# Expert loop of a graph and mixture kernel: the first weight matrix read at its home instead of from a fixed copy

## Chip, cores and metric

One core of a Trainium2 chip runs the whole program. The metric is device time in microseconds (us) of one execution; lower is better.

## What is computed

The input x is 2500 rows of 256 numbers. Three parts follow each other; only the last matters for the change.

- A graph network of three layers over 42,500 edges, and a linear attention block with its own small feed-forward part, are added to x.
- Each row of the sum is normalised. A softmax over eight experts picks the two best for each row. For an expert e the row is scaled by the expert's gain and bias, multiplied by a first matrix (256 x 1024), passed through gelu, and multiplied by a second matrix (1024 x 256):

```
xe = xn[None, :, :] * ln_g[:, None, :] + ln_b[:, None, :]
h = jax.nn.gelu(jnp.einsum('end,edh->enh', xe, W1) + b1[:, None, :], approximate=False)
y = jnp.einsum('enh,ehd->end', h, W2) + b2[:, None, :]
out = (weights[:, :, None] * sel).sum(axis=1)
```

The reference computes all experts for all rows; the kernel computes only the two that a row has chosen.

## The kernel before

**Up to the expert loop.** The engines run hand-written instruction streams that meet at barriers and semaphores; nothing is scheduled by a tool, so each engine works in the order of the code. Every number in a product is kept as two half-precision parts, high and low. The helper `three` (lines L1137 to L1139) therefore issues three matmuls for one product: high weights with high data, high with low, low with high. The weights of all eight experts are split this way into one large buffer, `mem`, 16,384 bytes a partition and expert: first matrix high, first matrix low, second matrix high, second matrix low. The size of one expert in elements is `EWN`, and `W1_HI`, `W1_LO`, `W2_HI`, `W2_LO` are offsets inside it.

**The blocks.** The 5000 pairs of a row and its expert are sorted into blocks of 128 rows of one expert each. `blk_e` holds each block's expert number, which is known only when the program runs. 44 blocks (`NB_MAIN`) always run; up to three more would run behind an `If`.

**The expert loop.** Five engines pass a block b along, in one of two sets of buffers (u = b mod 2):

- GpSimd gathers the block's 128 rows by an indirect DMA (L475), four blocks ahead.
- TensorE turns the block (`turn`, two fp32 transposes, L1390).
- VectorE applies the expert's gain and bias and splits the result (`widen`, L899, L902, L904). It also copies the expert's first matrix, high and low, 4096 elements a partition, to the fixed buffer `w1_now` (`fetch`, L910).
- TensorE multiplies by the first matrix (`hidden`): 8 column pieces by 2 row pieces by three = 48 matmuls of 128 columns. The matrix is the stationary side, the block the moving side.
- ScalarE applies gelu in eight pieces (L1117) and rounds to the high part (L1122); VectorE makes the low part (`low`, L914).
- TensorE multiplies by the second matrix (`outward`): 8 pieces by three = 24 matmuls of 256 columns. Here the second matrix is the moving side and is already read at its home in `mem`, at an address worked out from the expert. The expert number is loaded from `blk_e` to a register ahead of it (L1405).
- VectorE adds the bias (`result`, L921), and GpSimd scatters the rows (L480).

The loop body on TensorE holds two blocks: turn(b+2), hidden(b+1), outward(b), and the same once more. It runs 21 times; one hidden stands ahead of it, and one hidden and two outwards behind it. What sets the order is this list, and on VectorE the list fetch, widen, low, result. `hidden` waits for the copy (`e_w1`), for the widened block (`e_xe`) and for the gelu two blocks before (`e_gelu`).

Of the kernel before, what the change touches and what calls it, by code (L numbers as in the profile page):

```python
# [10 lines left out]
F32, F16 = mybir.dt.float32, mybir.dt.float16  # L11
I32, U32 = mybir.dt.int32, mybir.dt.uint32

P = 128
N = 2500
D = 256
KD = D // P
# [26 lines left out]
NE = 8  # L44
H = 1024
# [31 lines left out]
def build(nc, I, out):  # L77
    ctx = contextlib.ExitStack()
    with ctx:
        ctx.enter_context(nc.allow_non_contiguous_dma(reason="small parameter rows"))  # L80
        TOP = 211968
        mem = ctx.enter_context(nc.sbuf_tensor("mem", [P, TOP // 2], F16))
        view = split_memory(mem)
        ps = ctx.enter_context(nc.psum_tensor("ps", [P, 8, 512], F32))
# [3 lines left out]
        def S(name):  # L88
            if name not in names:
                names[name] = ctx.enter_context(nc.semaphore(name))  # L90
            return names[name]
# [17 lines left out]
        WR_B = ACC_B + NT * D * 4  # L109
# [17 lines left out]
        C_B = RC_B + 15360  # L127
# [97 lines left out]
        W1_HI, W1_LO, W2_HI, W2_LO = (i * 2048 for i in range(4))  # L225
        EWN = EW // 2
# [35 lines left out]
        blk_e = small([NB], I32)  # L262
# [10 lines left out]
        hf = view(WR_B + 3072, [2, KH, P], F32)  # L273
        h_hi, h_lo = view(WR_B + 11264, [2, KH, P], F16), view(WR_B + 15360, [2, KH, P], F16)
        x_in, y_out = view(WR_B + 19456, [2, D], F32), view(WR_B + 21504, [2, D], F32)
        w1_now = view(WR_B + 23552, [2, 2, KD, H], F16)
        assert WR_B + 23552 + 16384 <= C_B
        y1, y2 = view(0, [NT, D], F32), view(NT * D * 4, [NT, D], F32)

        PHASES1 = 3  # L280
# [226 lines left out]
        def _(v):  # L507
# [43 lines left out]
            for q, (t0, t1) in enumerate(X_PARTS):  # L551
                last = q == len(X_PARTS) - 1
                v.wait_ge(S(f"x_in{q}"), 32 if last else 16)
                for t in range(t0, t1 + last):
                    ins = v.bn_stats(st6[:, t, :], acc[:, t, :])
            step(ins)
            for t in range(NT):
                ins = v.bn_aggr(mv[:, t, :], st6[:, t, :])
# [5 lines left out]
            for t in range(NT):  # L564
                ins = v.tensor_scalar(xn[:, t, :], acc[:, t, :], mv[:, t, 0:1], rstd[:, t:t + 1], ALU.subtract, ALU.mult)
            ins.then_inc(S("xn"), 1)

            for i, (hi, lo, raw) in enumerate(HALF_LIST[:-1]):
                v.wait_ge(S("w_hi"), i + 1)
                ins = v.scalar_tensor_tensor(lo, raw, WS, hi, ALU.mult, ALU.subtract)  # L570
            ins.then_inc(S("w_lo"), 1)

            for i in range(2 * NC):
                k, c = divmod(i, NC)
# [35 lines left out]
            for G in range(KD):  # L610
                v.tensor_copy(wqT[:, G, 0:D], ps[:, 1, G * D:(G + 1) * D])
                ins = v.tensor_copy(wqT[:, G, D:D + 1], cols[:, 104 + G:105 + G])
# [20 lines left out]
            for b in range(NT // 4):  # L633
# [4 lines left out]
                for t in range(4):  # L638
                    ins = v.scalar_tensor_tensor(kv_z[:, t], ps[:, t, :], 1.0 / WS, bias_kv, ALU.mult, ALU.add)
# [9 lines left out]
                for z0, n0, w in ((0, 0, D), (D, D, P), (D + P, D + P + 1, P)):  # L649
                    ins = v.tensor_tensor(kv_n[:, :, n0:n0 + w].rearrange("p t (s c) -> p t s c", c=HC), kv_z[:, :, z0:z0 + w].rearrange("p t (s c) -> p t s c", c=HC),  # L650
                                          kst2[:, :, z0 // HC:(z0 + w) // HC].rearrange("p t (s o) -> p t s o", o=1).to_broadcast([P, 4, w // HC, HC]), ALU.mult)
# [5 lines left out]
            for G in range(KD):  # L657
                v.tensor_copy(sk[:, G:G + 1], ps[:, 4 + G, P:P + 1])
                ins = v.tensor_tensor(kvt[:, G].rearrange("p (a c) -> p a c", c=HC), ps[:, 4 + G, 0:P].rearrange("p (a c) -> p a c", c=HC),
                                      gbkv[:, 2:3, :].to_broadcast([P, 4, HC]), ALU.mult)  # L660
# [9 lines left out]
            for G in range(KD):  # L670
                v.tensor_copy(retb[:, G:G + 1], ps[:, 2 + G, D:D + 1])
                ins = v.tensor_copy(mT[:, G, :], ps[:, 2 + G, 0:D + 1])
# [134 lines left out]
            for t in range(NT):  # L807
                ins = v.max(mx[:, t, :], logit[:, t, :])
# [94 lines left out]
                v.wait_ge(S("e_xw"), b + 1)  # L903
                v.tensor_tensor(xe_lo[:, u], xe, xe_hi[:, u], ALU.subtract).then_inc(S("e_xe"), 1)  # L904

            def fetch(b, u):

                e = v.value_load(blk_e[0:1, bass.ds(b, 1)], min_val=0, max_val=NE - 1)
                v.wait_ge(S("e_h"), b + 1)
                v.tensor_copy(w1_now[:, u].rearrange("p s k h -> p (s k h)"), mem[:, bass.ds(e * EWN + W1_HI, 2 * KD * H)]).then_inc(S("e_w1"), 1)  # L910

            def low(b, u):
                v.wait_ge(S("e_hi"), b + 1)
                v.tensor_tensor(h_lo[:, u], hf[:, u], h_hi[:, u], ALU.subtract).then_inc(S("e_lo"), 1)  # L914
# [7 lines left out]

            v.wait_ge(S("b2_in"), 16)
            widen(0, 0)
            fetch(0, 0)
            widen(1, 1)
            fetch(1, 1)
            low(0, 0)

            def two_blocks(bb, stores):  # L930
                fetch(2 * bb + 2, 0)
                widen(2 * bb + 2, 0)
                low(2 * bb + 1, 1)
                result(2 * bb, stores, 0)
                fetch(2 * bb + 3, 1)
                widen(2 * bb + 3, 1)
                low(2 * bb + 2, 0)
                result(2 * bb + 1, stores, 1)
# [6 lines left out]
            result(NB_MAIN - 1, NPAIR - 1, 1)  # L945
            with v.If(blocks(v) > NB_MAIN):
                for b in range(NB_MAIN, NB):
                    fetch(b, b % 2)
                    widen(b, b % 2)
                    low(b, b % 2)  # L950
                    result(b, b // 2, b % 2)
# [182 lines left out]
        def _(pe):  # L1134
            def three(out_, w_hi, w_lo, x_hi, x_lo, first, last):

                pe.matmul(out_, w_hi, x_hi, start=first, stop=False)  # L1137
                pe.matmul(out_, w_hi, x_lo, start=False, stop=False)  # L1138
                return pe.matmul(out_, w_lo, x_hi, start=False, stop=last)  # L1139
# [251 lines left out]
                ins.then_inc(S("e_turned"), 1)  # L1391

            def hidden(b, u):
                pe.wait_ge(S("e_w1"), b + 1)
                pe.wait_ge(S("e_xe"), b + 3)
                pe.wait_ge(S("e_gelu"), b + 1)
                for j in range(KH):
                    for k in range(KD):
                        js = slice(j * P, (j + 1) * P)
                        ins = three(ps[:, 2 * u + j // 4, (j % 4) * P:(j % 4 + 1) * P], w1_now[:, u, 0, k, js], w1_now[:, u, 1, k, js],  # L1400
                                    xe_hi[:, u, k], xe_lo[:, u, k], k == 0, k == KD - 1)
                ins.then_inc(S("e_h"), 1)

# [59 lines left out]
```

## Time and profile before

| | us |
|---|---|
| median of 3 runs | 1024.41 |
| lowest, highest | 1024.38, 1025.52 |
| the profiled execution's own time | 1025.2 |
| its span in the profile | 1023.4 |
| expert loop on TensorE, first hidden to last outward | 725.7 to 982 |

Times in the profile count from the start of its span. A digit in a line of 40 slices is the share of a slice in tenths, and each slice is 25.6 us long. PE is TensorE's matmuls, PEld its weight loads; an engine's name with a q behind it (PEldq) is that engine's sequencer. Matmuls are pipelined: a new one starts before the last has ended, so what one costs is the distance between two starts, not its duration. A name in square brackets behind a row is what the engine had waited for.

### The profile page before, as it was taken

The numbers are of one execution on the slowest core, as the hardware profiler recorded it, in microseconds if no ns is written. First come the engines' busy times: TensorE is split into PE (matmuls) and PEld (weight loads), VectorE is DVE, ScalarE is ACT, GpSimd is POOL, SyncE is SP. The second block draws the span as 40 slices with busy tenths as digits, with TensorE's granted clock in tenths as the row PEclk, the third lists the DMA queues.
The fourth block names the chain that finished last, engine by engine and source line by source line (L and its number), as shares of the span: only waits on it lengthen the run. The fifth ranks groups of instructions, "written<-read, shape, count | busy, mean of one in ns | idle before, by whom it ended". The sixth has DMA issues, their size and how long they took to land. (4 is left out here: it accounts for less than half of the span.)

```text
span 1023.4 us, 19733 instructions
## 1 busy us (share of the span) xinstructions
PE 836.2 (82%) x6563; PEld 549.6 (54%) x6564; DVE 587.8 (57%) x1082; ACT 354.1 (35%) x798; POOL 207.5 (20%) x205
## 2 busy tenths in 40 slices
PE   0357667698899999999999999582599999999920
PEld 0234445354344444444444445481599999999920
DVE  7977986555474224222151235878467777777706
ACT  0434644723120112101021123290255656555510
POOL 6104333000000010001000111100244444444310
PEclk9977776999899999999999999855699999999965
DMA  9000000000000000000000332741111111111108
GB/s 290 12 1 1 1 1 1 1 1 2 1 1 0 0 1 1 1 0 0 1 0 2 119 126 83 264 167 42 27 47 46 46 46 51 41 51 43 39 25 293
DMA packets 35194, 47.90 MB, mean 47 GB/s; under 512 B 5690, under 2 KB 29748, under 8 KB 35028
## 3 DMA queue, kind: packets, MB, share of 16 engines
q1 hardware_dynamic: 27776, 34.82, 10.1%
q0 software_dynamic: 4544, 12.20, 3.8%
q10 hardware_dynamic: 2836, 0.38, 0.3%
q8 instruction: 23, 0.38, 0.2%
q14 instruction: 15, 0.12, 0.0%
HBM read 36.44 MB, written 10.95 MB: 46 GB/s over the span
## 5 line engine op out<-in xcount | busy, mean ns | idle before, releaser
L1137 PE MATMUL ps<-mem 128*128 128x128 f16 (+3 forms) x1376 | 332.2, 267 | 13.0 <-DVE mem L914 4.4
L1138 PE MATMUL ps<-mem 128*128 128x128 f16 (+3 forms) x1376 | 333.9, 267 | 0.0
L1139 PE MATMUL ps<-mem 128*128 128x128 f16 (+3 forms) x1376 | 333.1, 266 | 0.0
L1329 PE MATMUL ps<-mem 128*128 (+1 forms) x1200 | 255.4, 374 | 0.0
L1329 PEld LDWEIGHTS ps<-mem 128*128 128x128 f16 x1200 | 117.4, 98 | 135.6
L1137 PEld LDWEIGHTS ps<-mem 128*128 128x128 f16 (+1 forms) x1376 | 135.9, 99 | 56.6 <-issue 13.5
L1138 PEld LDWEIGHTS ps<-mem 128*128 128x128 f16 (+1 forms) x1376 | 135.9, 99 | 34.9 <-issue 1.6
L1139 PEld LDWEIGHTS ps<-mem 128*128 128x128 f16 (+1 forms) x1376 | 136.2, 99 | 33.7 <-issue 2.2
L753 DVE TENSOR_TENSOR mem<-ps,mem 128x512 f32 (+2 forms) x30 | 19.0, 674 | 205.5 <-PE ps L1329 205.5
L1117 ACT ACTIVATE mem<-ps,mem 128x128 f32<-128x128 f32 x352 | 95.5, 383 | 110.2 <-PE ps L1139 110.2
L459 POOL TENSOR_TENSOR mem<-mem 128x512 f32<-128x512 f32 (+1 forms) x30 | 38.0, 1284 | 334.0 <-ACT mem L1068 334.0
L1073 ACT ACTIVATE mem<-mem 128x512 f32 (+2 forms) x30 | 18.1, 620 | 243.4 <-DVE mem L759 243.4
L480 POOL DMA_INDIRECT yrows<-mem x44 | 65.2, 1482 | 137.5 <-DVE mem L921 137.5
L1189 PE MATMUL ps<-mem 128*128 128x80 f16 x640 | 50.5, 227 | 50.8 <-DVE mem L629 26.8
L1002 ACT ACTIVATE mem<-ps 128x320 f16<-128x320 f32 x160 | 61.1, 433 | 85.6 <-PE ps L1189 83.4
L914 DVE TENSOR_TENSOR mem<-mem 128x1024 f16<-128x1024 f32 x44 | 53.9, 1225 | 49.8 <-ACT mem L1122 49.8
L1189 PEld LDWEIGHTS ps<-mem 128*128 128x128 f16 x640 | 35.6, 112 | 68.7 <-DVE mem L629 29.7
L910 DVE COPY mem<-mem 128x4096 f16 x44 | 54.5, 1238 | 18.7 <-PE ps L1139 11.7
L475 POOL DMA_INDIRECT mem<-xrows,mem x44 | 43.2, 983 | 75.5 <-DVE mem L878 54.7
L627 DVE TENSOR_TENSOR mem<-mem 128x2048 f16<-128x2048 f16 x40 | 50.0, 1250 | 0.0
L1122 ACT ACTIVATE mem<-mem 128x1024 f16<-128x1024 f32 x44 | 46.5, 1057 | 1.4
L1061 ACT ACTIVATE mem<-ps 128x256 f32 x60 | 22.8, 382 | 65.9 <-PE ps L1139 65.9
(244 smaller groups left out, 841.5 us busy)
## 6 DMA issues: line engine op xcount, KB each, us to landing
mem<-L_ffn_W SPq DMA_DIRECT2D x16, 1024.0 KB, 7.6
mem<-yrows SPq DMA_DIRECT2D x8, 512.0 KB, 7.3
xrows<-mem SPq DMA_DIRECT2D x5, 512.0 KB, 9.0
out<-mem SPq DMA_DIRECT2D x4, 512.0 KB
mem<-x SPq DMA_DIRECT2D x2, 768.0 KB, 5.5
mem<-L_gnn_W SPq DMA_DIRECT2D x3, 512.0 KB, 9.6
mem<-L_gnn_Wf SPq DMA_DIRECT2D x4, 256.0 KB, 10.1
mem<-L_ffn_b SPq DMA_DIRECT2D x1, 1024.0 KB, 4.7
```

Source lines behind the costliest of these rows:

```text
L480: pool.indirect_dma_start(out=yrows, out_offset=bass.IndirectOffsetOnAxis(ap=y_row[:, b:b + 1], axis=0), in_=y_out[:, b % 2], in_offset=No ...
L627: v.tensor_tensor(src_hot[b % 2], iota_p.rearrange("p (o n) j -> p o n j", o=1).to_broadcast([P, BG // 2, P, 2]), lo_b.to_broadcast([P, BG ...
L910: v.tensor_copy(w1_now[:, u].rearrange("p s k h -> p (s k h)"), mem[:, bass.ds(e * EWN + W1_HI, 2 * KD * H)]).then_inc(S("e_w1"), 1)
L914: v.tensor_tensor(h_lo[:, u], hf[:, u], h_hi[:, u], ALU.subtract).then_inc(S("e_lo"), 1)
L1002: a.activation(at[:, c * NT:(c + 1) * NT, o:o + UNIT * GW].rearrange("p s (g d) -> p s g d", d=GW), ps[:, 6 + u % 2, 0:UNIT * KEYS].rearra ...
L1117: ins = a.activation(hf[:, u, j], ps[:, 2 * u + j // 4, (j % 4) * P:(j % 4 + 1) * P], ACT.Gelu, bias=cols[:, bass.ds(KH * e + j, 1)], scal ...
L1122: a.activation(h_hi[:, u], hf[:, u], ACT.Copy).then_inc(S("e_hi"), 1)
L1137: pe.matmul(out_, w_hi, x_hi, start=first, stop=False)
L1138: pe.matmul(out_, w_hi, x_lo, start=False, stop=False)
L1139: return pe.matmul(out_, w_lo, x_hi, start=False, stop=last)
L1189: ins = pe.matmul(ps[:, 6 + u % 2, i * KEYS:(i + 1) * KEYS], src_hot[b % 2][:, k, :, j], key_hot[b % 2][:, k, :, j], start=True, stop=True)
L1329: ins = pe.matmul(ps[:, bass.ds(2 * (c % 2) + f, 1), 0:n], g_[:, s_, f * P:(f + 1) * P], at[:, bass.ds(c * NT + s_, 1), 0:n], start=s_ == ...
```

## The change

`fetch` is gone from VectorE, with its buffer and its semaphore. `hidden` loads the block's expert number to a register of TensorE, as `outward` does, and reads the first matrix at its home. The stationary side of each matmul of `hidden` then has an address worked out from that register.

```diff
--- before.py
+++ after.py
@@ -273,8 +273,6 @@
         hf = view(WR_B + 3072, [2, KH, P], F32)
         h_hi, h_lo = view(WR_B + 11264, [2, KH, P], F16), view(WR_B + 15360, [2, KH, P], F16)
         x_in, y_out = view(WR_B + 19456, [2, D], F32), view(WR_B + 21504, [2, D], F32)
-        w1_now = view(WR_B + 23552, [2, 2, KD, H], F16)
-        assert WR_B + 23552 + 16384 <= C_B
         y1, y2 = view(0, [NT, D], F32), view(NT * D * 4, [NT, D], F32)
 
         PHASES1 = 3
@@ -903,12 +901,6 @@
                 v.wait_ge(S("e_xw"), b + 1)
                 v.tensor_tensor(xe_lo[:, u], xe, xe_hi[:, u], ALU.subtract).then_inc(S("e_xe"), 1)
 
-            def fetch(b, u):
-
-                e = v.value_load(blk_e[0:1, bass.ds(b, 1)], min_val=0, max_val=NE - 1)
-                v.wait_ge(S("e_h"), b + 1)
-                v.tensor_copy(w1_now[:, u].rearrange("p s k h -> p (s k h)"), mem[:, bass.ds(e * EWN + W1_HI, 2 * KD * H)]).then_inc(S("e_w1"), 1)
-
             def low(b, u):
                 v.wait_ge(S("e_hi"), b + 1)
                 v.tensor_tensor(h_lo[:, u], hf[:, u], h_hi[:, u], ALU.subtract).then_inc(S("e_lo"), 1)
@@ -922,17 +914,13 @@
 
             v.wait_ge(S("b2_in"), 16)
             widen(0, 0)
-            fetch(0, 0)
             widen(1, 1)
-            fetch(1, 1)
             low(0, 0)
 
             def two_blocks(bb, stores):
-                fetch(2 * bb + 2, 0)
                 widen(2 * bb + 2, 0)
                 low(2 * bb + 1, 1)
                 result(2 * bb, stores, 0)
-                fetch(2 * bb + 3, 1)
                 widen(2 * bb + 3, 1)
                 low(2 * bb + 2, 0)
                 result(2 * bb + 1, stores, 1)
@@ -945,7 +933,6 @@
             result(NB_MAIN - 1, NPAIR - 1, 1)
             with v.If(blocks(v) > NB_MAIN):
                 for b in range(NB_MAIN, NB):
-                    fetch(b, b % 2)
                     widen(b, b % 2)
                     low(b, b % 2)
                     result(b, b // 2, b % 2)
@@ -1391,13 +1378,13 @@
                 ins.then_inc(S("e_turned"), 1)
 
             def hidden(b, u):
-                pe.wait_ge(S("e_w1"), b + 1)
+                e = pe.value_load(blk_e[0:1, bass.ds(b, 1)], min_val=0, max_val=NE - 1)
                 pe.wait_ge(S("e_xe"), b + 3)
                 pe.wait_ge(S("e_gelu"), b + 1)
                 for j in range(KH):
                     for k in range(KD):
-                        js = slice(j * P, (j + 1) * P)
-                        ins = three(ps[:, 2 * u + j // 4, (j % 4) * P:(j % 4 + 1) * P], w1_now[:, u, 0, k, js], w1_now[:, u, 1, k, js],
+                        o = e * EWN + k * H + j * P
+                        ins = three(ps[:, 2 * u + j // 4, (j % 4) * P:(j % 4 + 1) * P], mem[:, bass.ds(o + W1_HI, P)], mem[:, bass.ds(o + W1_LO, P)],
                                     xe_hi[:, u, k], xe_lo[:, u, k], k == 0, k == KD - 1)
                 ins.then_inc(S("e_h"), 1)
 
```

The helper lines L1137 to L1139 are L1124 to L1126 after the change.

On TensorE, the start of the loop body up to the first matmuls of hidden, before (L1388 and L1390 belong to turn, L1394 and L1395 to the waits of hidden):

```order
L1388 ISA
L1390 MATMUL ps<-mem 128x128 x2
L1394 REGISTER_ALU
L1395 REGISTER_ALU
L1137 MATMUL ps<-mem 128x128
L1138 MATMUL ps<-mem 128x128
L1139 MATMUL ps<-mem 128x128
L1137 MATMUL ps<-mem 128x128
L1138 MATMUL ps<-mem 128x128
L1139 MATMUL ps<-mem 128x128
```

The same place after the change (L1375 and L1377 belong to turn, L1381 is the register load):

```order
L1375 ISA
L1377 MATMUL ps<-mem 128x128 x2
L1381 ISA
L1381 TENSOR_LOAD mem
L1381 ISA x2
L1382 REGISTER_ALU
L1383 REGISTER_ALU
L1124 ISA
L1124 MATMUL ps<-mem 128x128
L1125 MATMUL ps<-mem 128x128
L1126 ISA
L1126 MATMUL ps<-mem 128x128
```

A register load and 32 register instructions, two for each triple, have joined the 48 matmuls of a hidden; the outward keeps the 16 that it had.

On VectorE, inside the loop, from one block's low to the next block's widen, before (L914 low, L917 and L921 result, L908 and L910 fetch, L893 and L899 widen):

```order
L914 TENSOR_TENSOR mem<-mem 128x1024
L917 TENSOR_LOAD mem
L917 ISA x2
L921 ISA
L921 SCALAR_TENSOR_TENSOR mem<-ps,mem 128x256
L908 TENSOR_LOAD mem
L908 ISA x2
L910 ISA
L910 COPY mem<-mem 128x4096
L893 TENSOR_LOAD mem
L893 ISA x2
L899 ISA
```

The same place after the change (L906 low, L909 and L913 result, L891 and L897 widen):

```order
L906 TENSOR_TENSOR mem<-mem 128x1024
L909 TENSOR_LOAD mem
L909 ISA x2
L913 ISA
L913 SCALAR_TENSOR_TENSOR mem<-ps,mem 128x256
L891 TENSOR_LOAD mem
L891 ISA x2
L897 ISA
```

The copy is gone with its register load; widen follows result at once.

## Rows read from the trace of the kernel before

**Rows 1.** the page: busy time, clock in 40 slices of the span.

```profile
PE 836.2 (82%) x6563; PEld 549.6 (54%) x6564; DVE 587.8 (57%) x1082; ACT 354.1 (35%) x798; POOL 207.5 (20%) x205
...
PEclk9977776999899999999999999855699999999965
...
```

**Rows 2.** TensorE in order of time: start us, us, what; hidden, then outward.

```profile
843.41 0.22 PE L1138 MATMUL ps<-mem 128*128 128x128 f16 x1
843.47 0.22 PE L1139 MATMUL ps<-mem 128*128 128x128 f16 x1
...
843.76 0.27 PE L1139 MATMUL ps<-mem 128*128 x1
843.87 0.27 PE L1137 MATMUL ps<-mem 128*128 x1
...
```

**Rows 3.** the chain that ended last: start us, us, what.

```profile
...
773.33 0.23 PE ps L1137
...
953.36 0.23 PE ps L1137
...
```

**Rows 4.** TensorE sequencer (PEldq), two outwards: count, min/median/max ns, first, last start.

```profile
...
L1137 PEldq FUSED_REGOPS  x8: 46/46/60, 837.7 to 839.5; - x8
...
L1137 PEldq FUSED_REGOPS  x8: 46/46/60, 843.4 to 845.2; - x8
...
```

**Rows 5.** the same in the graph layers, whose weight address is computed too.

```profile
...
L1137 PEldq FUSED_REGOPS  x2: 46/53/60, 284.6 to 284.8; - x2
...
L1139 PEldq FUSED_REGOPS  x2: 46/46/46, 284.7 to 285.0; - x2
...
```

**Rows 6.** the same: register load, loop end, behind either turn.

```profile
...
L1405 PEldq FUSED_REGOPS  x2: 46/98/151, 842.5 to 843.0; - x2
...
L1417 PEldq ALU_OP  x1: 32/32/32, 845.5 to 845.5; - x1
...
L1395 PEldq ALU_OP  x1: 32/32/32, 846.1 to 846.1; - x1
...
L1395 PEldq ALU_OP  x1: 32/32/32, 839.9 to 839.9; - x1
...
```

**Rows 7.** VectorE: the copy; who waited for line L904.

```profile
...
L910 DVE COPY mem<-mem x39: 1226/1243/1255, 753.5 to 967.1; 128x4096 f16 x39
...
  PEld ps L1137: 4.1, 18
...
```

**Rows 8.** start of the expert loop, in order of time.

```profile
723.64 0.43 DVE L904 TENSOR_TENSOR mem<-mem 128x256 f16<-128x256 f32 x1
...
725.70 0.29 PE L1137 MATMUL ps<-mem 128*128 128x128 f16 x1 [3.06 <-DVE mem L910]
...
728.87 0.31 PE L1137 MATMUL ps<-mem 128*128 128x128 f16 x1
...
```

**Rows 9.** TensorE: behind hidden(0), outward(0), hidden(2), outward(42), outward(43).

```profile
729.97 0.39 PE L1390 MATMUL ps<-mem 128*128 128x128 f32 x2
...
735.14 0.28 PE L1137 MATMUL ps<-mem 128*128 x1 [2.10 <-DVE mem L914]
...
739.67 0.22 PE L1137 MATMUL ps<-mem 128*128 128x128 f16 x1
...
972.61 0.27 PE L1137 MATMUL ps<-mem 128*128 x1
...
977.67 0.28 PE L1137 MATMUL ps<-mem 128*128 x1 [2.28 <-DVE mem L914]
...
```

**Rows 10.** two stretches: busy us (x count), clock (PEclk), DMA share, GB/s.

```profile
186.40:254.60 68.20, 56.97 (x499) 31.96 (x498) 39.58 (x56) 31.12 (x73) 0.00 (x0) 1.00 0.00 1
735.90:739.30 3.40, 3.40 (x18) 2.44 (x17) 2.62 (x6) 0.88 (x1) 0.00 (x0) 0.50 0.01 2
...
```

**Rows 11.** weight loads of 44 products of 5 columns, in order of time.

```profile
10.52 0.65 PEld L1146 LDWEIGHTS ps<-mem 128*128 128x128 f16 x21 [10.18 <-issue]
...
11.11 0.66 PEld L1146 LDWEIGHTS ps<-mem 128*128 128x128 f16 x21
...
```

## The prediction

> **What bounds the kernel now.** The page comes first: TensorE is busy for 82% of the span, at full clock in nearly all of the last third [rows 1]. In order of time the matmuls of the expert loop stand without gaps: those of a hidden start 0.056 us apart, those of an outward 0.11 us apart [rows 2]. The chain that ended last gives the pace: from 773.33 to 953.36 lie 16 loop bodies of two blocks, 11.25 us each [rows 3]. Of these, 96 matmuls at 0.056, 48 at 0.109 and four transposes (0.22 us for two, by the same timeline) make 11.05 us. So TensorE's array bounds the loop, and 0.2 us a body is left for waits. VectorE, which loses the copy, is not the bound; what it holds up are 18 waits of 4.1 us together, for line L904 [rows 7].
>
> The second thing to see is TensorE's sequencer. It must bring 56 ns per matmul in a hidden and 109 ns in an outward. In an outward, which already computes addresses, the sequencer's register instructions each last 46 ns, but the first of a triple comes eight times from 843.4 to 845.2, so a triple takes 1.8/7 = 0.257 us, for two register instructions and three matmuls [rows 4]. The array needs 3 x 0.109 = 0.328 us for it, so the sequencer keeps ahead. Is 0.257 its own pace, or the queue's? The register load for that outward began at 842.5 [rows 6], and the outward's first register instruction came at 843.4, when the last matmuls of the hidden were starting on the array [rows 2]: the queue had all but run dry, and nothing held the sequencer back. The graph layers say the same for the very form that the change introduces, a computed address on the weight side: four register instructions at 284.6, 284.7, 284.8 and 285.0 [rows 5], some 0.125 us apart, with matmuls of 512 columns that last far longer than that.
>
> **The change part by part.** *The copy goes.* 39 copies of 1.24 us stand in this stretch [rows 7], 44 in all. VectorE has room, so they are worth only the waits they cause: at most 0.2 us a body, and at the start the way from the end of L904 (723.64 + 0.43 = 724.07) to the first matmul at 725.70, which is 1.6 us [rows 8]. From below their worth is zero.
>
> *Register instructions join.* A hidden has 16 triples of 3 x 0.056 = 0.168 us on the array. The sequencer now needs 0.257 us for each, the figure of an outward, whose triple has the same make-up. A hidden grows from 2.69 to 16 x 0.257 = 4.11 us. No trace shows this form with 128 columns. From below, 0.248 (two steps of 0.124, without the odd longer one); from above, 0.275. I take 0.257, measured next door.
>
> *A register load joins.* From its first instruction (842.5) to the first matmul's register instruction (843.4) it is 0.8 to 0.95 us, as the starts are rounded; I take 0.85 [rows 6]. Before, one load a block was hidden, because the queue held matmuls of a hidden. Now the sequencer is late all the time, and both loads of a block count in full.
>
> *The sum.* The sequencer's own time for a body after the change: two hiddens 8.22, two outwards 2 x 8 x 0.257 = 4.11, four loads 3.40, the middle turn 0.15 (an outward that starts at 837.7 [rows 4] ends near 839.75 by its 2.06 us, and what follows the turn starts at 839.9) and the turn with the loop's branch 0.65 (845.5 to 846.1) [rows 6]: 16.53 us. The array needs 11.05, so it waits. That is 5.28 us more than 11.25, and for 20 bodies 105.6 us.
>
> The ends: hidden(0) starts 1.6 us earlier but at half clock, where 30 matmuls took 725.70 to 728.87, 0.106 us each [rows 8]; it ends near 729.2 instead of 729.97. From there to outward(0) at 735.14 it is 5.2 us of gelu, rounding and low part [rows 9], which covers most of the slower hidden(1): 0.65 + 0.85 + 4.11 + 0.85 behind the sequencer's own 728.2 gives 734.7. Then 2.06 + 0.15 + 0.85 to hidden(2) at 737.8 instead of 739.67: 1.9 us gained. From hidden(2) to outward(43) it is 977.67 - 739.67 = 238.0 us now [rows 9]. After: 20 x 16.53 = 330.6, then hidden(42) 4.11, a load, outward(41) 2.06, the loop's exit 0.3, a load, hidden(43) 4.11, and from there the 5.1 us that lie between 972.61 and 977.67, in which outward(42) is hidden: 17.4. Together 348.0, so +110.0, less 1.9: **+108.1 us**. On the profiled execution's own 1025.2 us that is 1133.3; the median lies 0.8 us below that execution, so 1132.5.
>
> Covered at no cost: other engines. ScalarE's 2.2 + 1.1 and VectorE's 1.2 us of a block fit between hidden(b) and outward(b), which lie over 8 us apart after the change. 
>
> **Rivals.** *A: the clock falls.* The array would pause within each triple and at each load. For it: with the pauses about the first outward, the clock fell to half [rows 9, 10]. Against: from 186.4 to 254.6 TensorE was busy 57 of 68 us, with waits in between, and the clock stayed full; and the half clock of 735.9 to 739.3 ended while matmuls stood gapless [rows 10]. At half clock a body would be bound by the array again, 96 x 0.106 + 48 x 0.214 + 0.9 = 21.4 us, gapless, and the clock would return. So it would alternate; half of each gives 19.0 us a body, 2.4 x 20 = 49 us more: 1181. The Trainium skill, TensorE: Matmul & The Clock Gate, "A second HAM failure mode: psum-queue depth-cycling", says that short idles between groups of matmuls can make the clock swing between its two levels; by that rule this rival comes true, while the stretch at 186.4 did not show it.
>
> *B: register instructions cost what they last.* If only 46 ns each counted, and 28 ns a matmul, as 22 products of 5 columns took 0.59 us [rows 11], a triple would need 2 x 46 + 3 x 28 = 176 ns. A hidden would take 2.82, a body 2 x (0.85 + 1.41) + 0.8 + 2 x (0.85 + 2.82) = 12.7, 1.4 x 20 = 29 us more: 1053. Against it stand 0.257 us and the 0.125 us steps [rows 4, 5]. The same page, "Wait — 56ns, not 53.3ns?", gives about 25 ns as the least distance of matmuls, or about 62 with hardware decode off; the 28 ns of the trace agree with the first, and with 62 a triple of this rival would take 278 ns.
>
> *C: not slower.* The queue hides all of it: the sequencer runs so far ahead that neither the 32 instructions nor the load reach the array. It decides where a triple costs the sequencer under 0.168 us and the loads find the queue full. Then the 0.2 us of waits a body and the 1.6 us at the start are won: 1024.4 - 4 - 1.6 = 1018.8. A measured queue that ran dry at every outward speaks against it.
>
> *D: the change doesn't do what it says*, for instance if the addresses were worked out once. The order of instructions shows 32 of them a hidden, and the copy gone. No chance of its own.
>
> **Numbers.** Forecast 0.84, A 0.06, B 0.06, C 0.04. The forecast's own bounds: a triple at 0.248 and loads of 0.75 us take off 9.5 + 9; a triple at 0.275 and loads of 0.95 add 19 + 9. That is 1114 to 1160; I let the range reach a little further, 1110 to 1163, for instruction fetching in a longer loop body, which nothing here prices. It leaves out A, B and C, 0.16. Only C is faster by over 0.2% (about what a measurement of this kernel can tell from no change): 0.04; the same 0.01; slower 0.95.
>
> **What would show it.** The distance of loop bodies on TensorE goes from 11.25 to 16.5 us. In a hidden, triples start 0.257 us apart with the array idle between them; register instructions L1124 and L1126 stand 0.12 us apart; 0.8 us gaps stand ahead of hiddens and outwards. The clock stays full from 750 us on. VectorE's busy time falls by 54 us. I am wrong if triples of a hidden come at 0.17 us, if the loads leave no gap, or if the clock falls inside the loop.

## The result, and the profile after

| | us |
|---|---|
| after, median of 4 runs | 1133.11 (1130.55 to 1133.57) |
| before, on the same chip, median of 4 runs | 1024.97 (1024.38 to 1026.92) |
| ratio | 1.1046 [1.1023, 1.1069] |
| own time of the profiled execution after | 1130.55, span 1128.8 |

The kernel became 10.5% slower, 0.6 us off the forecast of 1132.5. Three views show where the time went. The page of the kernel after, with the clock in 40 slices of 28.2 us (answers to [rows 1]; L1124 is the first matmul of a triple):

```profile
PE 902.7 (80%) x6563; PEld 575.8 (51%) x6564; DVE 536.8 (48%) x1038; ACT 354.1 (31%) x798; POOL 185.2 (16%) x205
...
PEclk9877868998999999999999965599999999999985
...
PE 28%; issue 4%; DVE 2%; POOLq 1%; DMA 1%; ACT 0%; DVEq 0%; ACTq 0%; SPq 0%
...
L1124 PE MATMUL ps<-mem 128*128 128x128 f16 (+3 forms) x1376 | 372.2, 270 | 53.4 <-issue 42.0
...
```

VectorE's busy time fell by 51 us and nobody gained by it. The count of matmuls is the same, 6563, but the third line, the chain of work that ended last, now contains 4% "issue", time in which the engine waited for nothing that the profile shows. The same line of the kernel before:

```profile
...
PE 24%; DVE 2%; DMA 1%; POOLq 1%; ACT 1%; issue 0%; DVEq 0%; ACTq 0%; SPq 0%
...
```

The chain that ended last, one loop body and the start of the next (start us, us, what; answers to [rows 3]):

```profile
...
850.03 0.75 issue
850.78 0.28 PE ps L1124
853.93 0.23 PE ps L1124
858.14 0.66 issue
858.80 0.28 PE ps L1124
861.83 0.59 issue
862.42 0.23 PE ps L1124
866.59 0.80 issue
...
```

From 850.03 to 866.59 it is 16.56 us; the median over the loop is 16.58, where it was 11.25. The rows read in turn: a gap ahead of an outward, 0.75; outward and turn to 853.93; a hidden to 858.14, the end of its last matmul, which is 4.21 us; a gap of 0.66, an outward, a gap of 0.59 behind the loop's turn; a hidden of 4.17. Ahead of the hidden behind the middle turn there is hardly a gap.

Inside a hidden (answers to [rows 2]): TensorE in order of time.

```profile
...
853.42 0.38 PE L1377 MATMUL ps<-mem 128*128 128x128 f32 x2
853.93 0.23 PE L1124 MATMUL ps<-mem 128*128 128x128 f16 x1
853.99 0.22 PE L1125 MATMUL ps<-mem 128*128 128x128 f16 x1
854.05 0.23 PE L1126 MATMUL ps<-mem 128*128 128x128 f16 x1
854.18 0.23 PE L1124 MATMUL ps<-mem 128*128 128x128 f16 x1
...
```

The matmuls of a triple start 0.06 us apart, and the next triple starts 0.13 us behind the last of them: 0.25 us for three, where the array needs 0.168. So it is idle for about a third of a hidden. The duration column says 0.23 us a matmul, so the engine looks busy all the same; only the starts show the pauses. The sequencer's rows for the same hidden, and the register load ahead of the hidden at 853.93 (answers to [rows 4, 6]):

```profile
L1124 PEldq FUSED_REGOPS  x16: 46/46/51, 853.8 to 857.7; - x16
...
L1126 PEldq FUSED_REGOPS  x16: 46/46/46, 854.0 to 857.8; - x16
...
L1381 PEldq FUSED_REGOPS  x2: 46/98/151, 852.8 to 853.3; - x2
L1381 PEldq TENSOR_LOAD <-mem x1: 313/313/313, 852.9 to 852.9; - x1
...
```

15 steps in 3.9 us are 0.26 us a triple. A window of the whole loop, its columns as in [rows 10]:

```profile
750.10:1085.00 334.90, 292.23 (x2988) 236.26 (x2986) 118.89 (x236) 132.34 (x369) 75.38 (x77) 1.00 0.10 31
...
```

TensorE is busy for 292 of 335 us, and the granted clock is 1.00, the upper level of 2.4 GHz, throughout.

The start and the end, TensorE in order of time (answers to [rows 8, 9]; 721.17 is the first turn):

```profile
721.17 1.12 PE L1377 MATMUL ps<-mem 128*128 128x128 f32 x4 [6.92 <-SPq L301]
723.86 0.29 PE L1124 MATMUL ps<-mem 128*128 128x128 f16 x1 [1.57 <-DVE mem L902]
...
737.61 0.23 PE L1124 MATMUL ps<-mem 128*128 128x128 f16 x1
...
1086.41 0.28 PE L1124 MATMUL ps<-mem 128*128 x1 [1.27 <-DVE mem L906]
...
```

The first turn of the kernel before, and its granted clock about its last outward (columns as in [rows 10]):

```profile
721.53 1.11 PE L1390 MATMUL ps<-mem 128*128 128x128 f32 x4 [6.90 <-SPq L303]
...
978.20:981.60 3.40, 3.40 (x18) 2.46 (x17) 0.00 (x0) 0.00 (x0) 0.90 (x1) 0.50 0.13 43
...
```

The two profiled executions differ by 105.4 us, and these rows split it. The first turn comes 0.36 earlier, before the change plays any part. From there to hidden(2) it is 16.44 us instead of 18.14: 1.70 gained. From hidden(2) to outward(43) it is 348.80 instead of 238.0 us: 110.8 lost. From outward(43) to the end it is 42.4 instead of 45.7 us: 3.3 gained, half because the last outward runs at full clock (before, the granted clock was 0.50 from 978.2 to 981.6), half because the last scatter landed in 2.61 us instead of 4.43.

### The profile page after: what moved, and what is told of

Same layout as the page of the kernel before. It is cut to its first block and busy times, and to the rows that moved or that the text cites. A ratio compares the mean times of both kernels' runs of the same rounds, so it can differ in the third digit from the quotient of the medians.

```text
span 1128.8 us, 21033 instructions
## 1 busy us (share of the span) xinstructions
PE 902.7 (80%) x6563; PEld 575.8 (51%) x6564; DVE 536.8 (48%) x1038; ACT 354.1 (31%) x798; POOL 185.2 (16%) x205
## 5 line engine op out<-in xcount | busy, mean ns | idle before, releaser
L1124 PE MATMUL ps<-mem 128*128 128x128 f16 (+3 forms) x1376 | 372.2, 270 | 53.4 <-issue 42.0
L1126 PE MATMUL ps<-mem 128*128 128x128 f16 (+3 forms) x1376 | 371.1, 270 | 0.0
L1125 PE MATMUL ps<-mem 128*128 128x128 f16 (+3 forms) x1376 | 366.3, 266 | 0.0
L1124 PEld LDWEIGHTS ps<-mem 128*128 (+1 forms) x1376 | 134.0, 97 | 128.4 <-issue 73.3
L1126 PEld LDWEIGHTS ps<-mem 128*128 (+1 forms) x1376 | 134.2, 98 | 43.4 <-issue 2.2
L1125 PEld LDWEIGHTS ps<-mem 128*128 (+1 forms) x1376 | 136.1, 99 | 34.2 <-issue 1.5
L906 DVE TENSOR_TENSOR mem<-mem 128x1024 f16<-128x1024 f32 x44 | 53.9, 1225 | 199.4 <-ACT mem L1109 199.4
L478 POOL DMA_INDIRECT yrows<-mem x44 | 43.4, 986 | 267.4 <-DVE mem L913 267.4
L897 DVE TENSOR_SCALAR mem<-ps,mem 128x128 f32<-128x128 f32 x88 | 32.1, 406 | 35.4 <-issue 29.5
## 6 DMA issues: line engine op xcount, KB each, us to landing
mem<-L_gnn_W SPq DMA_DIRECT2D x3, 512.0 KB, 10.5
```

The source lines that it names most:

```text
L478: pool.indirect_dma_start(out=yrows, out_offset=bass.IndirectOffsetOnAxis(ap=y_row[:, b:b + 1], axis=0), in_=y_out[:, b % 2], in_offset=No ...
```

## The experiments

The theory says: TensorE's sequencer sets the pace, and its time is a sum of register instructions (some 0.124 us each), register loads and turns. Its rivals differ from run to run. "After" and "before" are the kernels that were edited. Ratios are against the kernel before on the same chip, in the same session; its medians there were 1026.7, 1026.3 and 1026.2. A body is the median distance of loop bodies on TensorE. Times of single executions also differ ahead of the change's place: in the twelve profiles the first turn starts between 721.2 and 724.8 us, so the body is the safer measure of what an edit does in the loop.

| run | median us | ratio | body us |
|---|---|---|---|
| after | 1133.11 | 1.1046 [1.1023, 1.1069] | 16.58 |
| a1_load_only | 1037.27 | 1.0101 [1.0084, 1.0118] | 11.89 |
| a2_fixed_home | 1016.14 | 0.9907 [0.9889, 0.9924] | 11.09 |
| b1_half_regs | 1047.46 | 1.0205 [1.0188, 1.0222] | 12.49 |
| b2_no_load | 1022.48 | 0.9958 [0.9941, 0.9974] | 11.10 |
| b3_shared_load | 1118.17 | 1.0890 [1.0870, 1.0911] | 15.89 |
| b4_fixed_outward | 1076.19 | 1.0489 [1.0470, 1.0508] | 13.93 |
| c1_early_copy | 1021.16 | 0.9959 [0.9943, 0.9975] | 11.08 |
| b5_regs_no_load | 1103.21 | 1.0753 [1.0737, 1.0769] | 15.15 |
| a3_load_even | 1029.17 | 1.0031 [1.0019, 1.0043] | 11.42 |
| c2_early_copy_first_home | 1017.69 | 0.9927 [0.9911, 0.9943] | 11.11 |

### The home alone: a2_fixed_home

After, with the first matrix read at the home of expert 0, a fixed address. It leaves out the choice of the expert's first matrix.

```diff
             def hidden(b, u):
-                e = pe.value_load(blk_e[0:1, bass.ds(b, 1)], min_val=0, max_val=NE - 1)
...
-                        o = e * EWN + k * H + j * P
+                        o = k * H + j * P
-    mem[:, bass.ds(o + W1_HI, P)], mem[:, bass.ds(o + W1_LO, P)],
+    mem[:, o + W1_HI:o + W1_HI + P], mem[:, o + W1_LO:o + W1_LO + P],
```

> The changed kernel, but each hidden reads expert 0's first matrix at its fixed address, with no register load and no register instructions; the choice of the expert's first matrix is left out of the computation. What the copy alone was worth. Theory: the loop body falls from 11.25 to the array's 11.05 us and the start is 1.6 us earlier: 1019 us. Rival (reading the weights at their home, not the registers, is what costs): the time stays near 1133. Rival (the copy was hidden altogether): 1024.

Measured 1016.14, body 11.09. Reading at the home costs nothing; the whole loss is in the register load and the register instructions that give the address. The run is some 10 us faster than the kernel before, where the prediction's bound on the copy was 4 + 1.6 us. Two windows of this run, most of the loop and a stretch about the first outwards:

```profile
750.00:965.00 215.00, 215.00 (x2868) 202.74 (x2866) 116.19 (x234) 125.80 (x351) 74.42 (x76) 1.00 0.15 46
735.90:739.30 3.40, 3.40 (x55) 3.31 (x53) 2.30 (x5) 0.00 (x0) 1.24 (x2) 1.00 0.01 2
...
```

The array has no gap in the loop. The half clock of [rows 10] at 735.9 to 739.3 does not occur here, though TensorE is busy throughout in that window as well. 3.4 us at half clock hold 1.7 us of work at full clock, so such a stretch costs at most 1.7 us. The second such stretch of the kernel before, at the last outward, is missing in this run too.

### The load alone: a1_load_only and a3_load_even

Before, with the register load of the change ahead of every hidden (a1), or only ahead of the hidden behind the middle turn (a3). The register isn't used.

```diff
             def hidden(b, u):
+                pe.value_load(blk_e[0:1, bass.ds(b, 1)], min_val=0, max_val=NE - 1)
                 pe.wait_ge(S("e_w1"), b + 1)
```

> The kernel before, with copy and fixed buffer, and one more register load of the expert number ahead of each hidden, whose value is not used. Theory (the sequencer's time of a loop body decides once it passes the array's): plain matmuls cost the sequencer 28 ns each, so a body needs 2 x (0.85 + 2.06) + 2 x (0.85 + 48 x 0.028) + 0.8 = 11.0 us of the sequencer against 11.05 of the array; the time stays within 1024 to 1032 us. Rival (a register load always stops the array for its own 0.85 us): 44 x 0.85 = 37 us more, 1062 us.

Measured 1037.27, body 11.89: both expectations missed. TensorE at one loop turn of this run, then the sequencer's rows for the load ahead of that hidden (L1394) and for the next outward's (L1406):

```profile
...
854.16 0.38 PE L1390 MATMUL ps<-mem 128*128 128x128 f32 x2
855.06 0.22 PE L1137 MATMUL ps<-mem 128*128 128x128 f16 x1 [0.52 <-issue]
...
857.68 0.22 PE L1139 MATMUL ps<-mem 128*128 128x128 f16 x1
857.74 0.27 PE L1137 MATMUL ps<-mem 128*128 x1
...
```

```profile
L1394 PEldq TENSOR_LOAD <-mem x1: 303/303/303, 854.1 to 854.1; - x1
...
L1406 PEldq FUSED_REGOPS  x2: 46/98/151, 856.8 to 857.2; - x2
...
```

The sequencer starts the outward's load at 856.8, when the array still has from there to 857.74 to work on the hidden: 0.94 us, some 17 matmuls. That is all its lead: at every one of the 35 outwards whose load this trace shows, 16 matmuls of the hidden had yet to start, and so it is at the 37 that the trace of the kernel before shows. The array is then provided for until 0.94 + 2.62 (outward) + 0.22 (turn) = 3.8 us later; the sequencer needs 0.85 + 2.06 + 0.65 + 0.85 = 4.4 us to the first matmul of the hidden behind the loop's turn, and 3.9 behind the middle turn. So the array should wait 0.6 us at one and 0.1 at the other. The trace has 0.52 at the loop's turn, no gap at the middle one, and the body grew by 0.64 in all. The expectation had gone by the sum over a body, with 28 ns for a plain matmul, as if the sequencer could put aside all the time that it gains on a hidden. It can't: it is held at some 17 matmuls ahead.

a3 puts the load where only 0.1 us should be missing:

> The kernel before with one more register load, unused, but only ahead of the hidden that follows the turn in the middle of the body, not ahead of the one that follows the loop's branch. Theory (the sequencer can be ahead by some 17 matmuls and no more, so a stall shows where branch and load fall together): at the middle turn 0.15 + 0.85 us meet a lead of 0.56 us and the turn's own 0.22, so the body grows by 0.1 to 0.3 us, from 11.25 to about 11.4, against 11.89 with both: 1028 to 1032 us. Rival (each load costs the same 0.32 us): 11.57, 1033 us.

Measured 1029.17, body 11.42, a gap of 0.14 to 0.19 us in each: within the expectation.

### Fewer register instructions: b1_half_regs and b4_fixed_outward

b1 is after, with the low part of the first matrix at expert 0's fixed address: one register instruction a triple instead of two. It leaves out the right expert's low part.

```diff
-    mem[:, bass.ds(o + W1_HI, P)], mem[:, bass.ds(o + W1_LO, P)],
+    mem[:, bass.ds(o + W1_HI, P)], mem[:, k * H + j * P + W1_LO:k * H + j * P + W1_LO + P],
```

> The changed kernel, but the low part of the first matrix is read at expert 0's fixed address, so a triple of a hidden has one register instruction in place of two; the low part of the right expert is left out. Theory: the sequencer needs about 0.15 us a triple, under the array's 0.168; a body is 2 x (0.85 + 2.06) + 2 x (0.85 + 16 x 0.15) + 0.8 = 13.1 us and the time 1133 - 21.5 x 3.4 = 1060 us. Rival (cost in proportion, half of what the triple gained stays): triple 0.212 us, body 15.1, 1102 us.

Measured 1047.46, body 12.49. Most of the loss is gone, more than the theory said. The sequencer's rows for one hidden of this run:

```profile
L1124 PEldq FUSED_REGOPS  x16: 46/46/51, 850.5 to 852.4; - x16
...
```

15 steps in 1.9 us, 0.127 a triple, where the array needs 0.168. So a register instruction sets the sequencer back 0.124 to 0.128 us, and the three matmuls behind it ride along within that; I had taken 0.15. By this a hidden is 2.0 and a body 2 x (0.85 + 2.06) + 0.8 + 2 x (0.85 + 2.0) = 12.3. A cost in proportion to the instructions, as the rival had it, is refuted by 55 us.

b4 is after, with the second matrix at expert 0's fixed address: the outward keeps its load and loses its 16 register instructions. It leaves out the choice of the expert's second matrix.

```diff
-                    o = e * EWN + j * D
+                    o = j * D
-    mem[:, bass.ds(o + W2_HI, D)], mem[:, bass.ds(o + W2_LO, D)],
+    mem[:, o + W2_HI:o + W2_HI + D], mem[:, o + W2_LO:o + W2_LO + D],
```

> The changed kernel, but outward reads expert 0's second matrix at its fixed address: its 16 register instructions go, its load stays; the choice of the expert's second matrix is left out. Theory (the sequencer's times add up over the body, whatever the array does beside them): an outward costs the sequencer 24 x 0.028 = 0.67 us in place of 2.06, a body 16.5 - 2.8 = 13.8 us, 1133 - 21.5 x 2.8 = 1073 us, though the array's own 2.62 us for an outward stay. Rival (each phase takes the longer of array and sequencer; an outward is bound by the array at 2.62 us, so its register instructions are free): 1130 to 1133 us.

Measured 1076.19, body 13.93. Taking instructions away from an outward, which the array bounds when looked at alone, gives 57 us. An outward gives the sequencer less to do and the body shrinks by 2.65 us, so the sequencer's times add up over the whole body; where each phase took the longer of array and sequencer, nothing would have been gained.

### The loads: b2_no_load, b3_shared_load, b5_regs_no_load

b2 is after, with one expert number loaded ahead of the loop (all blocks take one expert's first matrix: the expert choice is left out).

```diff
+            e0 = pe.value_load(blk_e[0:1, 0:1], min_val=0, max_val=NE - 1)
             def hidden(b, u):
-                e = pe.value_load(blk_e[0:1, bass.ds(b, 1)], min_val=0, max_val=NE - 1)
+                e = e0
```

> The changed kernel, but the expert number for all hiddens is loaded once ahead of the loop (block 0's expert), the 32 register instructions of each hidden stay; the choice of the expert's first matrix is left out. Theory: two loads of 0.85 us leave each body: 16.5 - 1.7 = 14.8 us, 1133 - 21.5 x 1.7 = 1096 us. Rival (the load is hidden behind queued matmuls, as it was before): 1131 to 1133 us.

Measured 1022.48, body 11.10. As a test of the loads it failed: the order of instructions shows that the 32 addresses are now worked out once, in hidden(0), and kept in registers; in the loop no register instruction is left in a hidden. It says something else: matmuls that take their weights at an address in a register run at full pace. Working the address out costs, using it doesn't. The run is 6 us slower than a2 with the same body: its first turn comes 3.5 us later, and it has both half-clock stretches of the kernel before (granted clock 0.50 from 738.4 to 741.8 and from 977.3 to 980.7).

b5 mends this: the address comes from the loop's counter, so the 32 register instructions stay and only the load goes (the expert choice is left out again).

```diff
             def hidden(b, u, place=0):
-                e = pe.value_load(blk_e[0:1, bass.ds(b, 1)], min_val=0, max_val=NE - 1)
...
-                        o = e * EWN + k * H + j * P
+                        o = place * 64 + k * H + j * P
...
-                hidden(2 * bb + 1, 1)
+                hidden(2 * bb + 1, 1, bb)
...
-                hidden(2 * bb + 2, 0)
+                hidden(2 * bb + 2, 0, bb + 1)
```

> Takes the place of the run without a load (b2_no_load), in whose loop the 32 register instructions had gone too. The changed kernel, but the address of a hidden's weights is worked out from the loop's counter, not from a loaded expert number: 32 register instructions a hidden stay in the loop, both loads for hidden go; hidden(0) and hidden(43) outside the loop read a fixed address. The choice of the expert's first matrix is left out. Theory: each load is worth 0.69 us, as the shared load showed, so a body is 16.6 - 1.4 = 15.2 us, and 1133 - 21 x 1.4 - 2 = 1102 us. Rival (the register load, not the register instructions, is the main cost, for which the run without either would speak): near 1030 us.

Measured 1103.21, body 15.15. Two loads fewer make a body 1.43 us shorter, 0.71 each. b3 is after with one load in a body dropped the other way, the odd block's outward using the register of its hidden:

```diff
-                hidden(2 * bb + 1, 1)
+                e_odd = hidden(2 * bb + 1, 1)
...
-                outward(2 * bb + 1, 1)
+                outward(2 * bb + 1, 1, e_odd)
```

> The changed kernel, still computing everything; in the loop body the odd block's outward uses the register that its hidden loaded, so one of four loads of a body goes. Theory: 0.85 us less a body of 16.5, 21 bodies: 1133 - 18 = 1115 us. Rival (loads are hidden or run beside the matmuls): 1133 us.

Measured 1118.17, body 15.89: 0.69 us for that load. The two agree, and together with a2 they split the growth of a body: of the 16.58 - 11.09 = 5.49 us, loads make 1.43 and register instructions of hidden the other 4.06.

### The copy out of the way: c1_early_copy and c2_early_copy_first_home

Both start from before. If what the copy cost is waits, those can be had without any address. c1 moves the copy on VectorE from ahead of its own block's widen to behind the previous block's, and puts the first two ahead of the loop's first widen:

```diff
             v.wait_ge(S("b2_in"), 16)
-            widen(0, 0)
             fetch(0, 0)
-            widen(1, 1)
             fetch(1, 1)
+            widen(0, 0)
+            widen(1, 1)
+            fetch(2, 0)
             low(0, 0)
 
             def two_blocks(bb, stores):
-                fetch(2 * bb + 2, 0)
                 widen(2 * bb + 2, 0)
+                fetch(2 * bb + 3, 1)
                 low(2 * bb + 1, 1)
                 result(2 * bb, stores, 0)
-                fetch(2 * bb + 3, 1)
                 widen(2 * bb + 3, 1)
+                fetch(2 * bb + 4, 0)
```

> The kernel before, computing everything, with the copies elsewhere in VectorE's order: the first two ahead of the first widen, and in the loop the copy for block b+3 stands behind widen(b+2) and ahead of low(b+1), where VectorE waits 0.7 to 1.2 us for ScalarE. Theory: the waits of a body (0.2 us) and 1.2 us at the start go: 1024.4 - 4 - 1.2 = 1019 us. Rival: low(b+1) comes up to 0.5 us later and holds outward(b+1): 1024 to 1028 us.

Measured 1021.16, body 11.08. The loop did as expected, the start didn't. VectorE there:

```profile
722.81 2.36 DVE L910 COPY mem<-mem 128x4096 f16 x2 [5.09 <-SPq L303]
725.08 0.72 DVE L899 TENSOR_SCALAR mem<-ps,mem 128x128 f32<-128x128 f32 x2
...
```

and TensorE's first turn and first matmul of hidden(0):

```profile
722.03 1.12 PE L1392 MATMUL ps<-mem 128*128 128x128 f32 x4 [6.87 <-SPq L303]
726.70 0.27 PE L1139 MATMUL ps<-mem 128*128 128x128 f16 x1 [3.55 <-issue]
...
```

I had read VectorE's idle time ahead of the loop as room for two copies. It is the wait at a barrier, behind which they can only start, and so they held up the first widen: hidden(0) began 4.7 us behind the turn instead of 4.2. c2 keeps the early copies inside the loop, takes fetch(0) away, and lets hidden(0) alone read its matrix at home by the computed address:

```diff
-            fetch(0, 0)
-            fetch(1, 1)
             widen(0, 0)
             widen(1, 1)
+            fetch(1, 1)
             fetch(2, 0)
...
+            def hidden(b, u, home=False):
+                if home:
+                    e = pe.value_load(blk_e[0:1, bass.ds(b, 1)], min_val=0, max_val=NE - 1)
+                else:
+                    pe.wait_ge(S("e_w1"), b)
...
-            hidden(0, 0)
+            hidden(0, 0, True)
```

> The early copies of c1_early_copy in the loop, and the first hidden alone reads the first matrix at its home by a computed address, so that it waits for no copy. It runs at half clock, 0.32 us a triple on the array against 0.257 on the sequencer, and TensorE waits before it anyway. Theory: body 11.08 us, the start 1.6 us earlier than before: 0.993 to 0.994 of the kernel before. Rival (the register load and the address instructions hold the first hidden as long as the copy did): the same as c1_early_copy or worse, 0.996.

Measured 1017.69, ratio 0.9927 [0.9911, 0.9943]: faster than both kernels, and near a2, which has no copy at all. TensorE at its start, and VectorE in half a loop body:

```profile
721.85 1.12 PE L1391 MATMUL ps<-mem 128*128 128x128 f32 x4 [7.03 <-SPq L303]
724.54 0.29 PE L1138 MATMUL ps<-mem 128*128 128x128 f16 x1 [1.57 <-DVE mem L904]
...
```

```profile
841.39 0.49 DVE L904 TENSOR_TENSOR mem<-mem 128x256 f16<-128x256 f32 x1
842.48 1.23 DVE L910 COPY mem<-mem 128x4096 f16 x1 [0.61 <-issue]
843.80 1.23 DVE L914 TENSOR_TENSOR mem<-mem 128x1024 f16<-128x1024 f32 x1
...
```

hidden(0) starts 2.7 us behind the turn instead of 4.2. There its computed addresses are free: at half clock a triple takes the array 0.32 us. In the loop the copy stands behind widen, and TensorE has no gap there. Of the 8.1 us between the profiled executions of before and c2, 2.7 lie in the loop, 2.6 between the first turn and hidden(2), and 3.1 behind the start of outward(43), less 0.3 ahead of the first turn. Both half-clock stretches are missing in c2 while c1 has them, and the last scatter landed in 2.91 us instead of 4.43. So moving the copy is worth 2.7 us in the loop, and reading at the home brings hidden(0) 1.5 us forward; that either of them does away with the half-clock stretches or hastens the scatter is not shown.

## Why the prediction was right, and where it was not

**The sequencer becomes the bound: shown.** The forecast of 16.53 us a body met 16.58. Its largest term, 0.257 us a triple read off an outward next door, was measured at 0.26: from a hidden's first register instruction to the load behind it the median is 4.11 us, as forecast. (The 4.17 and 4.21 of the chain run from the start of the first matmul to the end of the last, which lasts 0.23.) b1 and b4 show that it is a sum over the sequencer's work. Rival C would need a triple under 0.168 us, and rival B's 0.176 us is as far off.

**The register load: right in the sum, not in its parts.** I took 0.85 us from the first instruction of a load to the register instruction of the first matmul, for all four loads of a body. Ahead of the hidden shown above it is more: the load begins at 852.8 and the first register instruction of the matmuls comes at 853.8. By the starts of the sequencer's instructions over the whole loop, it takes 0.85 and 0.76 us ahead of the two outwards of a body, 0.81 in the mean, and 0.96 ahead of a hidden, where two waits follow the load: 3.54 a body instead of 3.40. The two turns take 0.72 instead of 0.80 (0.13, 0.13 and 0.47 for the loop's end), an outward 2.05 and a hidden 4.11. These pieces fill the body: 2 x (0.81 + 2.05) + 2 x (0.96 + 4.11) + 0.72 = 16.58. So the loads were sized 0.14 too low and the turns 0.08 too high. Taking a load away gives 0.69 to 0.71 us (b3, b5), less than 0.81 and 0.96, as the waits behind it stay.

**Where I let the load be covered.** The prediction's "before, one load a block was hidden, because the queue held matmuls of a hidden" holds, but it did not ask how many. a1 showed it: some 17, and no more. The forecast for the change did not depend on it, since after the change the queue is near empty at the end of every hidden; my expectation for a1 did, and missed.

**Rival B's price.** Its 46 ns for a register instruction fell at once. In the expectation for b1 I replaced it by 0.15 us for one instruction and three matmuls, which was too much: it is 0.124, the matmuls being free.

**What the copy was worth: mis-sized.** I bounded it by 0.2 us a body and 1.6 at the start. In a2 the body gave 0.16 and hidden(0) came 2.6 us behind the turn instead of 4.2, both within the bound. But the profiled execution of a2 is 9.2 us shorter than that of the kernel before: 0.2 ahead of the first turn, 2.5 from there to hidden(2), 3.1 from hidden(2) to outward(43), and 3.4 behind it. Beyond the bound, two stretches at half clock went, at most 1.7 us each, and the last scatter landed in 2.62 us instead of 4.43. The copy alone does not delay the scatter: in c1, which keeps the copy, it landed in 2.60.

The same happened after the change: at the first and the last outward the clock stays at 1.00. So the forecast of the ends, made with their clock as before, erred: the first turn to hidden(2) came out close (1.70 gained against 1.9), and the tail gained 3.3 us where I had none, 1.7 of it from the clock. The loop, 110.8 against 110.0, took 0.8 back, and the first turn came 0.4 earlier. These make the 2.7 us by which the profiled execution's growth, 105.4, is below the 108.1 forecast. The median of the runs is 2.6 above that execution. So the agreement to 0.6 us is partly luck: the tail, which I had missed, and the spread between executions cancel. Why the scatter landed sooner was not followed up.

**The clock, rival A.** It did not come: with the array idle for about a third of each triple's 0.25 us, and gaps of 0.5 to 0.8 us three times a body, the granted clock was 1.00 from 750 to 1085. By the rule of the Trainium skill (TensorE: Matmul & The Clock Gate, "A second HAM failure mode: psum-queue depth-cycling") such idles may swing the clock; the trace speaks against it for this pattern. The stretch at 186.4 [rows 10] was the better guide. One sign in the prediction did not come as written: it had a gap of 0.8 us ahead of every hidden and outward, and ahead of the hidden behind the middle turn the gap is 0.1. Why half-clock stretches of 3.4 us came at the first and the last outward before, and not after or in a2, no run here settles. Both are also in a1, a3, c1 and b2, the last alone in b1 and b5, and neither in b3, b4 and c2. Waiting for the copy ahead of hidden(0) can't be the whole reason, as b2 has no copy and starts hidden(0) 2.6 us behind the turn, like a2.

**VectorE** lost 51 us, not 54. It waited 184 us in the loop for ScalarE's rounding, so it could not have mattered.

## What to carry to other kernels

An engine has two speeds to compare for each stage: what its array needs for an instruction, and what its sequencer needs to bring it. A copy to a fixed place on an idle engine can be the cheap way to keep addresses out of the instruction stream of the busy one. Where the matmuls are short, count register instructions per matmul, and look for the pace in starts, as durations hide the pauses. Before deleting work from an engine that is not the bound, ask whether moving it a few instructions away gives the same: here it gave the loop body of a kernel without the copy, 11.11 us against 11.09.

## What the hardware showed that I had not expected

- A register instruction of TensorE is recorded as 46 ns and costs its sequencer 0.124 us, and the matmuls behind it come along free, as far as tried here, up to three of them: 16 in 2.0 us for one a triple, 32 in 4.1 us for two.
- A register load costs 0.7 us of sequencer time (b3, b5), though the record of its TENSOR_LOAD in the trace is 0.3 us.
- The sequencer runs at most some 17 matmuls ahead of the array. With each matmul's weight load this is some 34 instructions. The same lead shows at half clock in the kernel before. The sequencer's first instruction behind hidden(0) there:

```profile
L1417 PEldq MOVE  x1: 29/29/29, 728.9 to 728.9; - x1
```

  At 728.87 [rows 8] the array was at the 31st of the 48, so 17 were left, though the sequencer had had 3 us for them. The Trainium skill (TensorE: Matmul & The Clock Gate, "Architectural detail: the array is 16× 32×32, not 1× 128×128") states a queue of 64 for TensorE; taken as matmuls and weight loads alike, that is an estimate of 32 matmuls, 15 x 0.056 = 0.8 us more of lead, behind which the load of a1 would have been hidden. It was not; the measured lead decides.
- Full clock held with the array idle for a third of the time: 11.05 us of matmul steps in a body of 16.58, at a granted clock of 1.00 from 750 to 1085.
